# The tile of the gates' sums, the split of the query weights and the statistics of the second chunk in an eight-core adaLN block

### What does this kernel compute?

```python
mod = (silu(c) @ wmod)              # 6 rows of 512 per batch: sa, ca, ga, sb, cb, gb
ga, gb = sign(ga)*max(|ga|, 0.25), the same for gb      # sign(0) is +1
h = layernorm(x) * (1 + ca) + sa    # x: (2, 1024, 512)
q, k, v = split(h @ Wqkv.T)         # 16 heads of 32 columns
x = x + ga * (softmax(q @ k.T / sqrt(32)) @ v @ Wproj.T + bproj)
h = layernorm(x) * (1 + cb) + sb
g, u = dequant(wq_gate) @ h, dequant(wq_up) @ h         # 1408 hidden columns, integer weights
x = x + gb * (dequant(wq_down) @ (silu(g) * u))
```

### What does the change do?

The sums of the gates (`gate_raw`) are placed over `partial` instead of `q_stage`. ScalarE's copy to them no longer waits for the queries' copies; its copies of the last two rows' partial products wait for the gates to be ready. On GpSimd the product of the gates stands ahead of the last key copies instead of behind them. VectorE makes the low part of the query weights, GpSimd that of the value weights alone and only after the low part of chunk 0. The statistics of chunk 1 come in two halves, each behind a tile of keys; its norm and the statistics of chunk 2 come one use later.

```diff
-STATS_AT = (None, ("Q", 0, 0), ("V", 1, 0))
-NORM_AT = (("K", 0, 1), ("K", 1, 0), ("V", 1, 1))
+STATS_AT = (None, ("V", 0, 0), ("V", 1, 0))
+NORM_AT = (("Q", 0, 0), ("K", 1, 0), ("V", 1, 1))
...
-    partial, _ = place("partial", [P, 2, D], FP32)
+    partial, at_partial = place("partial", [P, 2, D], FP32)
+    gate_raw, _ = place("gate_raw", [P, 2, D], FP32, at=at_partial)
...
-    gate_raw, _ = place("gate_raw", [P, 2, D], FP32, at=at_wraw + 8 * KT * KV)
...
             if kind == "P":
+                wait(act, gates_ready, 1 if i in (CB, SB) else 0)
                 nc.scalar.activation(partial[:, i % 2, :], bank, ACT.Copy).then_inc(bank_free[n % 2], 1)
...
             else:
-                wait_queries(act, 1)
                 nc.scalar.activation(gate_raw[:, i - GA, :], bank, ACT.Copy).then_inc(bank_free[n % 2], 1)
...
-        low_w()
+        low_w(0)
         split_x(0)
-        stats_x(1, range(CT // 2))
+        low_w(1)
         for ch in range(NCH):
...
                 evacuate(USE_AT[use])
-                if use == ("K", 0, 0):
-                    stats_x(1, range(CT // 2, CT))
+                if use[:2] == ("K", 0):
+                    stats_x(1, range(use[2] * CT // 2, (use[2] + 1) * CT // 2))
...
-                for part in (1, 2):
-                    pool.wait_ge(w_hi_ready[part], 1)
-                    nc.gpsimd.tensor_tensor(w_lo[:, part, :, :], w_raw[:, part, :, :], w_hi[:, part, :, :].bitcast(FP32),
-                                            ALU.subtract).then_inc(w_lo_ready[part], 1)
+                pool.wait_ge(w_hi_ready[2], 1)
+                pool.wait_ge(hT_lo_ready, KT)
+                nc.gpsimd.tensor_tensor(w_lo[:, 2, :, :], w_raw[:, 2, :, :], w_hi[:, 2, :, :].bitcast(FP32),
+                                        ALU.subtract).then_inc(w_lo_ready[2], 1)
...
-        restack_keys(pool, NCH - 1, range(2, 3), k_copied)
-
         pool.wait_ge(gates_sized, 1)
         nc.gpsimd.tensor_tensor(gates[:, :, :], gates[:, :, :], gate_raw[:, :, :], ALU.mult).then_inc(gates_ready, 1)
+        restack_keys(pool, NCH - 1, range(2, 3), k_copied)
```

More of the change, by code:

```diff
@@ L931, in take_max, with low_w @@
                 nc.vector.tensor_reduce(nmax[:, g % 2, :, :], half_max[:, g, :, :, :], AX.X, ALU.max, negate=True).then_inc(nmax_ready, 1)
-        def low_w():
-            dve.wait_ge(w_hi_ready[0], 1)
-            nc.vector.tensor_tensor(w_lo[:, 0, :, :], w_raw[:, 0, :, :], w_hi[:, 0, :, :].bitcast(FP32), ALU.subtract).then_inc(w_lo_ready[0], 1)
+        def low_w(part):
+            dve.wait_ge(w_hi_ready[part], 1)
+            nc.vector.tensor_tensor(w_lo[:, part, :, :], w_raw[:, part, :, :], w_hi[:, part, :, :].bitcast(FP32),
+                                    ALU.subtract).then_inc(w_lo_ready[part], 1)
         def split_x(ch):
```

### What did one profiled run look like?

One profiled execution on the slowest core, in us unless ns is written; L12 is line 12 of the kernel. 1 busy time (PEld: TensorE's weight loads), 2 busy tenths in 40 slices (PEclk: granted clock), 3 DMA queues, 4 the chain that ended last, 5 costly groups with the idle time before them and its releaser, 6 DMA issues.

```text
span 221.1 us, 4554 instructions; the slowest of 8 cores (211.7 to 221.1 us)
## 1 busy us (share of the span) xinstructions
PE 198.1 (90%) x1476; PEld 150.6 (68%) x1476; DVE 138.8 (63%) x256; ACT 90.1 (41%) x132; POOL 105.2 (48%) x93
## 2 busy tenths in 40 slices
PE   6988799989999992899989999998999979999970
PEld 6966479867779971586754655655665668999950
DVE  5533978769784872167876199999488773111141
ACT  2015525326715711122197658766464145222220
POOL 7620558406903470008999949387454141322220
PEclk9999999999999997599999999999999999999998
DMA  5999958968783983006469980593000000000002
GB/s 121 301 314 330 339 213 193 242 186 182 176 308 68 236 157 163 0 3 164 121 190 294 338 314 14 148 353 122 3 0 3 2 1 0 3 0 0 3 4 98
DMA packets 8521, 31.54 MB, mean 143 GB/s; under 512 B 1968, under 2 KB 2992, under 8 KB 6704
## 3 DMA queue, kind: packets, MB, share of 16 engines
q1 hardware_dynamic: 6512, 28.06, 41.3%
q0 software_dynamic: 1056, 2.62, 5.4%
q10 hardware_dynamic: 928, 0.54, 1.1%
HBM read 22.82 MB, written 0.52 MB: 106 GB/s over the span
## 4 chain that ended last, share of the span: by engine, by line
PE 51%; DMA 14%; POOL 9%; DVE 9%; issue 7%; SPq 4%; ACT 2%; ACTq 1%; DVEq 0%; POOLq 0%
PE S L691 9%; DMA w_raw<-wq 8%; PE S L552 7%; PE A L565 5%; PE M L701 5%; PE A L448 4%; PE M L528 4%; DMA q_stack<-q_stage 3%; PE A L581 3%; POOL k_stack L1138 3%; DMA k_stack<-stage 3%; SPq L277 2%; PE A L459 2%; POOL psum L1177 2%; POOL wp_raw L1165 2%
## 5 line engine op out<-in xcount | busy, mean ns | idle before, releaser
L926 DVE TENSOR_REDUCE half_max<-M 128x1 f32<-128x512 f32 x64 | 42.9, 688 | 22.5 <-PE M L528 21.4
L845 ACT ACTIVATE probs<-S 128x1024 f32<-128x1024 f32 x32 | 32.4, 1023 | 15.0 <-PE S L552 8.1
L1177 POOL TENSOR_TENSOR psum<-probs 128x1024 f32<-128x1024 f32 x12 | 28.9, 2414 | 14.6 <-ACT probs L845 14.3
L528 PE MATMUL M<-k_stack,q_stack 96*128 96x512 f32 x64 | 27.6, 433 | 1.3 <-DVE half_max L926 1.3
L277 POOL DMA_DIRECT2D k_stack<-stage x16 | 8.9, 563 | 35.4 <-DVE stage L920 35.4
L552 PEld LDWEIGHTS S<-q_stack,k_stack 97*128 97x128 f32 x128 | 17.8, 189 | 10.4 <-issue 9.9
L552 PE MATMUL S<-q_stack,k_stack 97*128 97x256 f32 x128 | 22.6, 299 | 1.2 <-ACT q_stack L801 0.6
L691 PEld LDWEIGHTS S<-xs,ffn_w_r 128*128 128x128 f32 x160 | 20.3, 190 | 0.8
L691 PE MATMUL S<-xs,ffn_w_r 128*128 128x256 f32 x160 | 20.7, 282 | 0.0
L995 DVE TENSOR_SCALAR_CACHE_REDUCE ffn_w_r<-ffn_int 128x704 fp32r<-128x704 uint32 x24 | 20.2, 877 | 0.0
L565 PE MATMUL A<-probs,v 128*32 128x256 f32 x256 | 19.8, 389 | 0.0
(11 more groups left out here) (120 smaller groups left out, 392.2 us busy)
## 6 DMA issues: line engine op xcount, KB each, us to landing
wmod_sb<-wmod SPq DMA_DIRECT2D x6, 1024.0 KB, 10.4
xin<-x SPq DMA_DIRECT2D x4, 1024.0 KB, 9.8
k_stack<-stage SPq DMA_DIRECT2D x32, 128.0 KB, 3.9
ffn_int<-wg SPq DMA_DIRECT2D x1, 2816.0 KB, 13.8
ffn_int<-wu SPq DMA_DIRECT2D x1, 2816.0 KB, 21.4
ffn_int<-wd SPq DMA_DIRECT2D x1, 2816.0 KB, 12.4
k_stack<-stage POOLq DMA_DIRECT2D x16, 128.0 KB, 3.7
wp_raw<-wproj SPq DMA_DIRECT2D x1, 1024.0 KB, 7.4
```

Of the source, the lines that this page charges most:

```text
L528: pe.matmul(M[:, n % 2, :], q_stack[b][0:STACK, hg, h, qt * P:(qt + 1) * P], k_stack[b][0:STACK, hg, h, half * BANK:(half + 1) * BANK], st ...
L845: nc.scalar.activation(probs[:, u % PSLOTS, :, :].rearrange("p h t -> p (h t)"), S[:, u % 2 * 2:u % 2 * 2 + 2, :].rearrange("p h t -> p (h ...
L926: nc.vector.tensor_reduce(half_max[:, g, h, qt, half:half + 1], M[:, n % 2, :], AX.X, ALU.max).then_inc(max_done, 1)
L1177: nc.gpsimd.tensor_tensor(psum2[:, j % 2, :, :], probs[:, 2 * j % PSLOTS, :, :], probs[:, (2 * j + 1) % PSLOTS, :, :], ALU.add).then_inc(p ...
```

### How long did it take before?

| what | value |
|---|---|
| time, median of 3 runs (lowest to highest) | 223.37 us (223.0 to 225.35) |
| time of the profiled execution | 222.67 us |
| its span, slowest core (2) | 221.1 us |
| spans of cores 0 to 7 | 215.2, 219.2, 221.1, 220.0, 217.6, 218.7, 220.1, 211.7 us |
| PE, DVE, ACT, POOL busy (core 2) | 198.1, 138.8, 90.1, 105.2 us |
| granted clock, 83 to 98 us (core 2) | 0.77, against 1.00 from 20 to 83 us |
| TensorE's wait for the copy to `gate_raw` ahead of the keys of chunk 3 | core 3: 2.5 us; core 7: 0.2 us |

### What happened to the run time?

The edit saved 2.6% of the run time.

| what | before | after |
|---|---|---|
| time, median of 6 runs | 223.32 us (222.87 to 225.35) | 217.8 us (217.47 to 224.01) |
| ratio | | 0.974, 95% interval 0.970 to 0.978 |
| median span of the eight cores, profiled execution | 218.9 us | 215.0 us |

The account below looks back on a forecast made before the run. TensorE was taken to bound the kernel. Core 2 saves 6.8 us plus 1 to 2 at the start, 8 to 9 in all; other cores save less, so the slowest span ends near 215: 216.3 us, range 212 to 219.5.

Parts of the forecast that it names:

- main mechanism: At 83 to 87 us, ScalarE's copy of the gates' sums waits 5.0 us for the queries' copies; a new tile ends this.
- early term: At the start, holding GpSimd back shortens VectorE's low parts and chunk 1's norm comes sooner: 1 to 2 us gained.
- two prices: Around the keys of chunk 3, core 2: TensorE stands 4.1 us, then loses 2.7 us at lower clock; 6.8 us saved.
- The feared way to no gain: First maxima of the second batch wait for the same query copies, clock falls there: about 222.5 us, or 224.
- GpSimd's order: Gates' product on GpSimd before the last key copies, off TensorE's path: 0, perhaps 1 us.
- The slowest core: Core 2 saves 8 to 9 us, core 3 about 4 + 1.5, core 5 2 to 3; slowest span near 215.

Follow-up runs that it names:

- early part: Kernel before with VectorE making query weights' low part, GpSimd's held back, chunk 1 statistics behind each key tile, norm one use later: 225.25 us, ratio 1.0082.

### Why was the prediction right, and which term of it was wrong?

The forecast was 216.3 us in a range of 212 to 219.5, against 217.8 measured (0.974 of before). Direction and main mechanism held. One term, the gain at the start, was wrong in sign, as far as TensorE's times up to the first scores show.

The main cause: the sums of the gates lay over the tile that the queries' copies read, so ScalarE's copy of them waited for those DMAs, and TensorE, which needed the bank, stood idle ahead of the keys of chunk 3. With that one wait put back into the changed kernel the time is 222.88 us against 223.37 before (ratio 0.9995, 0.9951 to 1.0039): all of the gain goes.

**Its two prices.** The forecast took 4.1 us of standing and 2.7 us of half clock on the core that was slowest, 6.8 us. (It read the second price against the same work "five us later"; by the rows it is eight us later, which changes nothing in the 2.7.) On that core the time from the transposes of chunk 3 to the first keys of chunk 3 went from 20.1 to 16.0 us, and from there to the first scores from 23.5 to 20.8: 4.1 and 2.7. That the second is a price of idling was shown by filling TensorE's idle time with unused products in the kernel before: the keys of chunk 3 started later than before, and yet every core took 20.8 or 20.9 us from there to the first scores. The granted clock was 0.50 (1.2 GHz) from 87 to 93 us before on core 2, and 1.00 after over the same work (us, then busy us and number of matmuls, weight loads and instructions on VectorE, ScalarE and GpSimd, then granted clock, DMA share, GB/s; first before, then after):

```profile
82.00:87.00 5.00, 1.13 (x4) 0.25 (x2) 1.38 (x3) 0.65 (x2) 0.00 (x0) 0.92 0.50 202
87.00:93.00 6.00, 5.80 (x13) 4.13 (x13) 1.23 (x1) 0.52 (x2) 0.00 (x0) 0.50 0.00 0
```

```profile
83.50:89.00 5.50, 4.55 (x22) 3.17 (x21) 3.79 (x6) 1.45 (x3) 0.00 (x0) 1.00 0.30 122
```

The Trainium skill, TensorE: Matmul & The Clock Gate, What's actually happening, says that the throttled clock is the default and activity releases it; the filled wait agrees, while the long stretch of the last section is not explained by it. The second price does not follow from the length of the wait alone: before, core 0 stood 2.2 us and kept its clock (20.8 us from there to the scores), core 4 stood 2.1 us and had 3.4 us at half clock (22.3 us).

**The stall does not move.** The feared way to no gain, that the first maxima of the second batch would wait for the same copies, did not come: from the keys of chunk 3 to the first scores every core takes 20.8 us, and no core has a wait of TensorE for those copies from 80 to 106 us.

**The early term was wrong.** The forecast said that holding GpSimd back gives about 2 us, that the norm of the second chunk "can come sooner", and counted 1 to 2 us. Only the first half is true. VectorE's two low parts fell from 3.48 to 1.29 us, yet from the first keys to the transposes of chunk 1 it takes 14.0 us, against 14.1. VectorE used to do half of the statistics of that chunk while it waited for the first key tile; the change puts the query weights' low part (1.22 us) there and each half of the statistics behind a key tile, so that the norm starts 11.8 us after the first keys (11.7 before) and TensorE waits 1.03 us for it. With GpSimd held back and the old order on VectorE, the norm starts 10.4 us after the first keys and the interval is 12.8 us. (The two moves, of the low part and of the statistics, were not run apart.) Moreover the two chunks behind it became 0.8 us longer together. The early part by itself, on the kernel before, makes it slower, 225.25 against 223.37 us, ratio 1.0082 (1.0043 to 1.012). So up to the first scores the term is not a gain of 1 to 2 us but a loss of about 0.8 within the change: from the first keys to the first scores the cores take 82.0 us (medians of the stages, added up), against 81.2 us in the kernel with only the gates' tile, its waits and GpSimd's order changed. (In time that kernel, at a median of 221.28 us, is not faster than the whole change: three of its four executions had cores with a long stretch at half clock. Whether the early part prevents that is open.) The step that failed was to read a gain from the shortened instruction, without following VectorE's list to the norm that TensorE waits for.

**GpSimd's order.** The forecast gave 0, perhaps 1 us for the gates' product ahead of the last key copies. No run changes it by itself. Two kernels that both keep the wait and have the early part, one with the old tile, waits and order on GpSimd and one with the new, took 225.25 and 222.88 us. So this or something beside it can be worth more than 1 us while the wait is in; with the wait gone it is not known.

**The slowest core.** The forecast gave the kernel less than the 8 to 9 us it counted on the worst core, as other cores had hardly waited, and put the slowest span near 215 us. The idea held, the sizes less so. The worst core gained 6.3 us (221.1 to 214.8 us of span), the median core 3.9 us (218.9 to 215.0). Core 7, which had waited 0.2 us, took 12.8 us from the first keys to the transposes before and 14.0 after; it had already had what the early part was to bring, since its GpSimd happened to begin 0.67 us after VectorE's last two low parts of chunk 0 did, against 0.11 us on core 2.

And the forecast had no term for what sets the slowest core once all cores take the same 82.0 us from the first keys to the first scores. That lies behind the last scores, where the cores take 53.2 to 56.1 us. The four longest (cores 3, 5, 6 and 7) have one or two periods of 3.4 us at half clock between 169 and 181 us. First core 6 after, then core 1, which has none (columns as above):

```profile
170.00:180.20 10.20, 8.60 (x43) 7.88 (x42) 4.65 (x10) 4.11 (x6) 1.96 (x3) 0.67 0.01 2
```

```profile
170.00:180.20 10.20, 8.41 (x65) 7.60 (x65) 5.94 (x12) 5.39 (x9) 2.34 (x6) 1.00 0.01 2
```

Before, the slowest core had none of these periods (53.6 us behind its last scores). So the slowest core ends at 215.9 to 216.3 us in the undisturbed executions, though the core that was worst ends at 214.8. Of the 1.5 us that are missing, the early term and this part are what the runs show; how they share it is not shown.

### What carries over to other kernels?

Before a tile is laid over another, ask what else reads it and what waits behind the copy: here a small copy inherited a DMA's landing, and a bank and TensorE stood behind it. Price a stall of TensorE by the work behind it too, at the lower clock: 2.7 us came on top of 4.1 on the slowest core. And a contention that is taken away is worth only what the next producer on the path allows; follow the engine's list from the freed instruction to the one that TensorE waits for.

### What did the runs show of the hardware?

**Two engines at once.** Two subtractions of 128x512 on VectorE took 3.48 us beside subtractions of 128x1024 on GpSimd that began 0.11 us after them, and 1.29 us with GpSimd held back. GpSimd's, before:

```profile
24.54 5.62 POOL L1151 TENSOR_TENSOR w_lo<-w_raw,w_hi 128x1024 fp32r<-128x1024 f32 x2 [11.86 <-ACT w_hi L754]
```

The Trainium skill, GPSIMD Engine Reference, Specifications, has GpSimd sharing its SBUF interfaces with VectorE, with contention where a VectorE instruction has two SBUF inputs; these rows agree. VectorE's subtraction of the query weights, also of two inputs, still took 1.22 us in the change though GpSimd's began 0.23 us after it, while GpSimd's took 3.26 us, against 2.39 on core 2 of the kernel with the early part alone, where it began as VectorE's ended:

```profile
26.65 2.39 POOL L1152 TENSOR_TENSOR w_lo<-w_raw,w_hi 128x1024 fp32r<-128x1024 f32 x1 [13.86 <-ACT w_hi L754]
```

**A long stretch at half clock that idle time does not explain.** Not expected: single cores have 17.1 us at half clock that begin 3 to 4 us after the first scores. Core 0 of the changed kernel's first profile, and core 2 of the same execution, which does not have it, at the same point of their work (us, busy us of each engine with its instructions, granted clock, DMA share, GB/s):

```profile
core 0: us, PE busy (x) PEld busy (x) DVE busy (x) ACT busy (x) POOL busy (x), PEclk, DMA share, GB/s
105.20:108.80 3.60, 2.71 (x15) 1.81 (x14) 3.31 (x5) 3.22 (x4) 3.51 (x1) 0.99 0.35 104
108.80:125.90 17.10, 17.10 (x90) 8.64 (x90) 5.85 (x10) 7.62 (x10) 9.24 (x5) 0.50 0.99 319
```

```profile
core 2: us, PE busy (x) PEld busy (x) DVE busy (x) ACT busy (x) POOL busy (x), PEclk, DMA share, GB/s
105.00:108.60 3.60, 2.71 (x14) 1.77 (x14) 3.23 (x5) 3.20 (x4) 3.48 (x2) 1.00 0.34 104
108.60:125.70 17.10, 17.10 (x169) 9.63 (x169) 10.12 (x18) 11.68 (x14) 11.28 (x7) 1.00 0.99 321
```

TensorE is as busy ahead of it on both (2.71 of 3.60 us) and busy throughout the stretch, in which core 0 does 90 instructions where core 2 does 169; it costs 7.5 us (from the first to the last scores 64.0 against 56.5 us). The profiles have it on one core with only the gates' tile, its waits and GpSimd's order changed, on two with GpSimd held back besides, and on one of the changed kernel with the wait put back, on none of the kernel before. One core with GpSimd held back, and one of the kernel before with its wait filled, have a shorter one of 6.8 us there. So idle time ahead of it is not what tells a core with the stretch from one without. What sets this stretch off is open.
